# Moving small norm arithmetic to ScalarE and reordering the opening of a two-layer tower

### What is the reference?

```python
def _layernorm(x, eps=1e-05):
    m = jnp.mean(x, axis=-1, keepdims=True)
    v = jnp.var(x, axis=-1, keepdims=True)
    return (x - m) / jnp.sqrt(v + eps)

emb = concat([emb_table[ids], stft_feat @ proj_w.T + proj_b], -1)   # (2, 1024, 256)
x = emb + layernorm(emb)                     # a norm of gain 1 added to its input
n = layernorm(x) * gamma + beta
# per direction (forward, backward), DI = 512 channels, 16 states:
u, z = split(n @ in_w.T)
u = silu(causal_conv4(u) + conv_b)
low = u @ xproj_w.T                          # 16 ranks, 16 B, 16 C
dt = softplus(low[:, :16] @ dt_w.T + dt_b)
h_t = exp(dt * A) * h_{t-1} + dt * B_t * u   # a scan over time
y = (sum_n h * C + u * D) * silu(z)
x = x + y @ out_w.T
```

### Which lines change?

For groups 0, 1 and 3, `gain` and `shift` are made by ScalarE instead of VectorE, from a negated mean that ScalarE makes too. For groups 2 and 3 ScalarE makes the factors `rstd` as exp(-0.5 ln(variance + eps)) instead of a root on ScalarE and a reciprocal on VectorE; the loads of the root's table go. The addition to `resid` of group 1 moves from ScalarE to VectorE, behind the convolution; that of group 0 moves behind the second tap. All four taps come ahead of the four silus on ScalarE. On TensorE the embedding of group 2 comes ahead of the projection to `low`, whose four blocks are now in one piece ahead of the transposes of group 1. On ScalarE the exp of `a_neg`, the copy of `low` and the copy of group 1 stand in another order.

```diff
--- before.py
+++ after.py
@@ -132,6 +132,7 @@
         rstd = sb("rstd", [P, GROUPS, 2, GRP])
         gain = sb("gain", [P, GROUPS, GRP])
         shift = sb("shift", [P, GROUPS, GRP])
+        minus_mean = sb("minus_mean", [P, GROUPS, GRP])
         eps = sb("eps", [P, 2])
         psum = ctx.enter_context(nc.psum_tensor("psum", [P, 8, BANK], F32))
         bank = [psum[:, i, :] for i in range(8)]
@@ -257,6 +258,7 @@
         norm_step = sem("norm_step")
         std_ready = sem("std_ready")
         eps_ready = sem("eps_ready")
+        mean_negated = sem("mean_negated")
         coef_ready = sem("coef_ready")
         banks01_used = sem("banks01_used")
         banks23_used = sem("banks23_used")
@@ -800,15 +802,12 @@
             pe.wait_ge(second_half_copied, 1)
             for m in range(MI):
                 project_first_u(m, FIRST_U[m])
+            pe.wait_ge(banks01_used, 1)
+            embed(2, range(GRP))
             pe.wait_ge(dt_loaded, 16 * DT_LOADS)
-            project_x(0, (0,))
+            project_x(0)
             pe.wait_ge(banks23_used, 1)
             transpose_group(1, bank[2:4])
-            pe.wait_ge(banks01_used, 1)
-            embed(2, range(GRP))
-            project_x(0, (1,))
-            project_x(0, (2,))
-            project_x(0, (3,))
             project_dt(0, 0)
             pe.wait_ge(u_convolved, MI)
             transpose_group(2, bank[4:6])
@@ -1083,6 +1082,27 @@
                 act.activation(std[:, i, 1, :], meanvar[:, i, :, 1], ACT.Sqrt, scale=1.0 + EPS, bias=eps[:, 1:2])
                 act.activation(std[:, i, 0, :], meanvar[:, i, :, 1], ACT.Sqrt, bias=eps[:, 0:1]).then_inc(std_ready, 1)
 
+            def rstd_by_log(i):
+
+                act.wait_ge(norm_step, NORM_STEPS * (i + 1))
+                act.activation(std[:, i, 1, :], meanvar[:, i, :, 1], ACT.Ln, scale=1.0 + EPS, bias=eps[:, 1:2])
+                act.activation(std[:, i, 0, :], meanvar[:, i, :, 1], ACT.Ln, bias=eps[:, 0:1]).then_inc(std_ready, 1)
+                act.wait_ge(std_ready, i + 1)
+                act.activation(rstd[:, i, :, :], std[:, i, :, :], ACT.Exp, scale=-0.5).then_inc(rstd_ready, 1)
+
+            def flip_mean(i, count):
+                act.mul(minus_mean[:, i, :], meanvar[:, i, :, 0], -1.0).then_inc(mean_negated, 1)
+                act.wait_ge(mean_negated, count)
+
+            def find_coefs(i):
+
+                act.wait_ge(rstd_ready, i + 1)
+                act.activation(gain[:, i, :], rstd[:, i, 0, :], ACT.Identity, bias=1.0)
+                for p in range(GRP):
+                    ins = act.activation(shift[:, i, p:p + 1], minus_mean[:, i, p:p + 1], ACT.Copy,
+                                         scale=rstd[:, i, 0, p:p + 1])
+                ins.then_inc(coef_ready, 1)
+
             def add_norm(i, tiles, banks_used=None):
 
                 act.wait_ge(coef_ready, i + 1)
@@ -1193,29 +1213,29 @@
 
             act.wait_ge(eps_ready, 2)
             deviation(0)
+            flip_mean(0, 1)
+            find_coefs(0)
             act.wait_ge(norm_loaded, 16 * NORM_LOADS)
             copy_first_half()
             deviation(1)
-            add_norm(0, range(GRP), banks01_used)
+            flip_mean(1, 2)
             act.wait_ge(u_loaded, 16 * U_LOADS)
             tap_first_u(0, FIRST_U[0])
+            find_coefs(1)
             tap_first_u(1, FIRST_U[1])
+            add_norm(0, range(GRP), banks01_used)
+            tap_first_u(2, FIRST_U[2])
             act.preload_act_table_set("silu_and_others")
-            silu_first_u(0)
-            tap_first_u(2, FIRST_U[2])
-            add_norm(1, range(GRP), banks23_used)
-            silu_first_u(1)
             tap_first_u(3, FIRST_U[3])
-            silu_first_u(2)
-            copy_group(1, 2)
-            silu_first_u(3)
-            act.preload_act_table_set("sqrt_and_others")
-            act.wait_ge(low_cleared, 1)
-            copy_low(0)
-            deviation(2)
+            for m in range(MI):
+                silu_first_u(m)
             exp_tables()
             act.wait_ge(dt_loaded, 16 * DT_LOADS)
             act.activation(a_neg[:, :, :, :], a_neg[:, :, :, :], ACT.Exp).then_inc(a_exp, 1)
+            act.wait_ge(low_cleared, 1)
+            copy_low(0)
+            copy_group(1, 2)
+            rstd_by_log(2)
             soft_exp(0, 0)
             soft_log(0, 0)
             copy_group(2, 4)
@@ -1233,8 +1253,9 @@
                         soft_exp(0, 1)
                         soft_log(0, 1)
                     if i == 3:
-                        deviation(3)
-                        exp_tables()
+                        rstd_by_log(3)
+                        flip_mean(3, 3)
+                        find_coefs(3)
                     if i == 8:
                         copy_group(3, 6)
                     if i == 10:
@@ -1451,12 +1472,12 @@
                 dve.scalar_tensor_tensor(out=shift[:, i, :], in0=meanvar[:, i, :, 0], scalar=-1.0, in1=rstd[:, i, 0, :],
                                          op0=ALU.mult, op1=ALU.mult).then_inc(coef_ready, 1)
 
-            def add_norm(i):
+            def add_norm(i, banks_used):
                 dve.wait_ge(coef_ready, i + 1)
                 for p in range(GRP):
                     ins = dve.tensor_scalar(resid[:, GRP * i + p, :], embed_tile(i, p), gain[:, i, p:p + 1],
                                             shift[:, i, p:p + 1], ALU.mult, ALU.add)
-                ins.then_inc(banks01_used, 1)
+                ins.then_inc(banks_used, 1)
 
             def tiles_of(t, n):
                 return resid[:, t:t + n, :].rearrange("p t d -> p (t d)")
@@ -1485,21 +1506,19 @@
                                         bank[5].rearrange("p (t k n) -> p k t n", t=2, k=KD)[:, k],
                                         affine[:, 0, k:k + 1], affine[:, 1, k:k + 1], ALU.mult, ALU.add)
             ins.then_inc(second_half_copied, 1)
-            find_coefs(0)
             tile_stats(1, (2, 3))
             mean_var(1)
             invert_std(1)
             make_norm(1)
-            find_coefs(1)
             dve.wait_ge(u_loaded, 16 * U_LOADS)
             for m in range(MI):
                 convolve_first_u(m, FIRST_U[m])
+            add_norm(1, banks23_used)
             tile_stats(2, range(GRP))
             mean_var(2)
-            invert_std(2)
             make_norm(2)
             find_coefs(2)
-            add_norm(2)
+            add_norm(2, banks01_used)
             def finish_dt(c, pair):
                 dve.wait_ge(dt_soft, 3 * (PAIRS * c + pair + 1))
                 dt = dt_s[slot_of(c)][:, 2 * pair:2 * pair + 2, :]
@@ -1558,9 +1577,6 @@
                 if c == 0:
                     if i == 1:
                         finish_dt(0, 1)
-                    if i == 3:
-                        invert_std(3)
-                        find_coefs(3)
                 if c > 0:
                     if i == 5:
                         add_out(c - 1, 0, SIDE_A)
```

### Where does the old version spend its time?

The page is one execution under the profiler, slowest core; times in us unless marked ns, Lnnn a source line. Parts: engine busy times, 40 slices in busy tenths (PEclk is TensorE's granted clock), DMA queues, the critical chain, the costliest instruction groups (busy, mean ns, idle before and its releaser), DMA issues.

```text
span 1193.7 us, 13195 instructions
## 1 busy us (share of the span) xinstructions
PE 996.1 (83%) x4436; PEld 672.3 (56%) x4436; DVE 987.9 (83%) x1115; ACT 638.1 (53%) x1049; POOL 893.0 (75%) x419
## 2 busy tenths in 40 slices
PE   7679859986997799879968986997655688999998
PEld 5355547555655564665546554754554574656554
DVE  5888999899989989998999899989999985354131
ACT  3876764665467546655764566567634331323432
POOL 4599899889979998998899889969999743020000
PEclk8889868977996799789878987996786699999999
DMA  8235444445444454444454444434585200000011
GB/s 250 93 112 176 142 143 147 156 150 167 142 140 132 158 172 147 134 163 157 131 165 149 148 148 162 159 118 152 177 294 179 81 1 1 1 0 1 1 36 36
DMA packets 86031, 149.82 MB, mean 126 GB/s; under 512 B 12017, under 2 KB 17991, under 8 KB 85673
## 3 DMA queue, kind: packets, MB, share of 16 engines
q1 hardware_dynamic: 85132, 148.38, 37.8%
q10 hardware_dynamic: 832, 0.60, 0.2%
HBM read 146.33 MB, written 2.62 MB: 125 GB/s over the span
## 4 chain that ended last, share of the span: by engine, by line
PE 53%; DVE 20%; ACT 9%; issue 9%; POOL 4%; DMA 4%; SPq 1%; POOLq 0%; DVEq 0%; ACTq 0%
PE psum L701 16%; PE psum L770 11%; DVE psum L1523 10%; PE psum L1038 5%; PE psum L746 4%; DVE state L1530 4%; DMA b_bc<-bc_scratch 4%; DVE state L1523 3%; ACT psum L1191 3%; PE psum L965 3%; PE psum L941 2%; POOL state L564 2%; PE psum L1013 2%; PE psum L928 2%; PE psum L709 2%
## 5 line engine op out<-in xcount | busy, mean ns | idle before, releaser
L564 POOL TENSOR_TENSOR state<-dtu,b_bc 128x1024 f32<-128x1024 f32 x255 | 595.1, 2367 | 12.0 <-PE psum L770 11.7
L770 PE MATMUL psum<-ident,state 128*128 128x128 f32 x2048 | 326.4, 320 | 160.6 <-DVE state L1530 145.8
L770 PEld LDWEIGHTS psum<-ident,state 128*128 128x128 f32 x2048 | 287.5, 167 | 256.2 <-DVE state L1530 132.1
L1191 ACT ACTIVATE psum<-dt,a_neg 128x512 f32<-128x512 f32 x512 | 332.9, 683 | 175.9 <-DVE state L1530 133.4
L583 POOL TENSOR_TENSOR state<-state,c_bc 128x1024 f32<-128x1024 f32 x88 | 208.2, 2366 | 47.1 <-issue 19.8
L1523 DVE TENSOR_TENSOR_SCAN psum<-psum,carry,state 128x512 f32<-128x512 f32 x168 | 206.0, 1272 | 8.4 <-ACT psum L1191 8.4
L1523 DVE TENSOR_TENSOR_SCAN psum<-psum,state 128x512 f32<-128x512 f32 x168 | 195.8, 1211 | 18.5 <-ACT psum L1191 15.9
L1530 DVE TENSOR_TENSOR state<-psum,c_bc 128x1024 f32<-128x1024 f32 x168 | 205.6, 1224 | 5.3
L701 PE MATMUL psum<-normT,fold_w 128*128 128x512 f32 x448 | 201.4, 592 | 0.0
L701 PEld LDWEIGHTS psum<-normT,fold_w 128*128 128x128 f32 x448 | 80.5, 190 | 81.1 <-issue 81.1
L1523 DVE TENSOR_TENSOR_SCAN state<-psum,carry,state 128x512 f32<-128x512 f32 x88 | 107.8, 1267 | 4.3 <-ACT psum L1191 4.3
(11 more groups left out here) (137 smaller groups left out, 1084.0 us busy)
## 6 DMA issues: line engine op xcount, KB each, us to landing
b_bc<-bc_scratch SPq DMA_DIRECT2D x256, 256.0 KB, 3.6
c_bc<-bc_scratch SPq DMA_DIRECT2D x256, 256.0 KB, 3.6
w<-in_w SPq DMA_DIRECT2D x2, 1024.0 KB, 7.7
out<-resid SPq DMA_DIRECT2D x8, 256.0 KB, 2.2
conv_bc<-in_f_conv_w SPq DMA_DIRECT2D x1, 1024.0 KB, 9.3
conv_bc<-in_b_conv_w SPq DMA_DIRECT2D x1, 1024.0 KB, 9.0
proj_w<-in_proj_w SPq DMA_DIRECT2D x1, 654.5 KB, 5.7
ids<-in_ids SPq DMA_DIRECT2D x2, 256.0 KB, 5.9
```

The source lines that it names most:

```text
L564: pool.tensor_tensor(state[:, n % RING, :, :], dtu_s[slot_of(c)][:, 2 * pair:2 * pair + 2, :], b_bc[:, r, :].unsqueeze(1).to_broadcast([P, ...
L770: mm = pe.matmul(y_block(t, m2), state[:, n % RING, m2, t * P:(t + 1) * P], ident[:, :], is_transpose=True, start=(opens and t % 2 == 0 an ...
L1191: act.activation(banks[:, m2, :], dt_s[slot_of(c)][:, m, :], ACT.Exp, scale=a_neg[:, d, q, m:m + 1]).then_inc(decay_ready, 1)
```

### What were the times without the change?

| | |
|---|---|
| median of 3 runs | 1199.65 us (1197.28 to 1202.25) |
| the profiled execution | 1195.48 us, span 1193.7 us |
| TensorE (PE) busy | 996.1 us, 83% |
| VectorE (DVE) busy | 987.9 us, 83% |
| ScalarE (ACT) busy | 638.1 us, 53% |
| GpSimd (POOL) busy | 893.0 us, 75% |
| ScalarE's table loads | 32 of 1283 ns, 41.1 us |
| the first exponentials of the scan (ScalarE) begin | 51.05 us |
| the first scan (VectorE) begins | 53.01 us |

### Faster or slower?

New time over old: 0.9955, so close to no change.

The changed kernel took 1192.50 us (median of 11 runs, 1190.56 to 1194.13) against 1196.74 us of the kernel before, run beside it (11 runs, 1194.99 to 1202.78). The medians differ by 4.2 us. The ratio of the means is 0.9955, with a 95% interval of 0.9939 to 0.9971: about 0.45%, or 5 us, faster. The forecast was 1197.8 us, with a range of 1193 to 1202.5 us: 1.8 us less than the 1199.65 us that three runs of the kernel before had given.

A forecast was written before the change was run, and what follows sets the result against it. The first 75 us were taken as bound by one chain of short steps across engines. First scan 1.5 to 1.7 us earlier (1.4 included), plus 0.3 us: about 1.8 of 1199.65 us, so 1197.8 us, range 1193 to 1202.5.

The forecast's parts named there:

- The convolution starts near 28.1 us: Opening: with the factors on ScalarE, the first convolution starts near 28.1 us, where VectorE sat in a gain until 30.22.
- The taps become the limit, so only 1.4 of 2.1 us are won; the convolution ends near 37.8 us: Opening: last tap at about 35.5 us on ScalarE, convolution ending near 37.8 instead of 39.2 us; minus 1.4 us.
- The table load that the logarithm makes needless brings softplus forward, to 43.2 us, where it waits for dt's projection: Opening, ScalarE: without a 1.28 us load, softplus starts at 43.2 instead of 44.92 us, waiting for dt's projection.
- Group 3's loads and VectorE's instructions leave the scan, worth 0.3 us: First scan units: two table loads and VectorE's group 3 gain and shift leave; ScalarE waits there anyway, 0.3 us allowed.
- A gain at the front arrives once, as a shift: Behind the first 75 us the scan stage keeps its pace, so a front gain arrives once; sum about 1.8 us.
- The strongest way to slower is that TensorE runs at the lower clock: Opening: group 1's copy and additions delay softplus, TensorE idles at lower clock, costing some 4 us: 1203.5 us.

### Why was the prediction wrong?

The forecast was a gain of 1.8 us, to 1197.8 us; measured were 1192.50 us against 1196.74 us, 4.2 us by the medians, and that is below the range, which began at 1193 us.

The main cause of the gain is that VectorE no longer makes gain and shift from two SBUF operands while GpSimd works, in two places.

- In the opening. The gain of group 1, four numbers, took 3.01 us, up to the end of GpSimd's fold (30.23 beside 30.21 us), with the convolution behind it. With only the factors of groups 0 and 1 moved to ScalarE the first finished dt came 2.24 us sooner, as much as with the whole change (2.19 us), and the kernel took 1195.31 us, a ratio of 0.9986. With this part alone taken out of the changed kernel it took 1194.92 us, 2.2 to 3.0 us more than two kernels of the same session that had it.
- In the scan. Gain and shift of group 3 held VectorE for over 3 us in front of the fifth unit. In all four kernels that keep them there the median of the mean granted clock is 0.869 or 0.870; in all six without them it is 0.875 to 0.879. Put back alone into the changed kernel, they took the clock from 0.878 to 0.870, and the kernel took 1195.30 us against 1192.50 us; these were different sessions, and against a kernel of its own session (two table loads added, gain and shift on ScalarE) it was 1.7 us. The ratios, 0.9965 and 0.9955, have intervals that overlap.

The steps of the prediction, one by one:

- "The convolution starts near 28.1 us": right, 27.93.
- "The taps become the limit, so only 1.4 of 2.1 us are won; the convolution ends near 37.8 us": this term was mis-sized. The last tap was done at 34.44 instead of the forecast 35.5, the twelve steps ran for 8.99 us without a gap, and the convolution ended at 36.92. From the same starting point 2.0 us were won there and 2.2 us at the finished dt. Of these only 1.0 us was left at the first scan, for which 1.5 to 1.7 us were forecast, and 1.7 us at TensorE's first sums of states, since group 3's embedding ran at half the clock and VectorE waited 1.34 us behind it. So the forecast of the opening came near what reached the scan by luck, with one term too small and a wait left out.
- "The table load that the logarithm makes needless brings softplus forward, to 43.2 us, where it waits for dt's projection": softplus did come sooner, at 42.09 us, behind ScalarE's own instructions and not behind the projection (done at 41.79 us), but this part of the change is worth nothing that the runs show. With the root of group 2 and its load put back alone, the first dt was finished at the same distance, 30.58 us, and the kernel took 1192.76 us. Nor was the new order: the old order with the new arithmetic took 1191.89 us.
- "Group 3's loads and VectorE's instructions leave the scan, worth 0.3 us": this step failed. It was right for the loads, which hide in ScalarE's wait (two loads added back: 1193.56 us), and right that the chain through the gate doesn't pass through VectorE's stall. (One row was misread there: what begins at 67.88 us is the gate's projection itself, not sums of states.) It overlooked that the stall delays unit 4's sums and leaves TensorE idle for 1.85 us, and that the granted clock, lower in most runs of every kernel that keeps the stall, goes with it. With the whole of group 3's part put back the kernel took 1196.50 us at a clock of 0.869.
- "A gain at the front arrives once, as a shift": this failed too. In the two traces the lead was 1.67 us at TensorE's first sums of states, 3.06 us behind the gate's projection, which TensorE ran at the full clock (3.45 us) instead of half (4.52 us), and 4.49 us at the end. At a clock of 0.877 or more the changed kernel took 1192.1 us and the kernel before 1195.0 us, 2.8 us apart; the kernel before often runs at a lower clock (25 of 77 runs at 0.867 or less, 1200.8 us), and the changed one never did in 11 runs. How much of the gain is shift and how much clock isn't shown: at 0.868 to 0.872 the kernel before took 1195.9 us (33 runs), and with groups 0 and 1 alone moved, the opening 2.2 us shorter, still 1195.6 us (8 runs).
- "The strongest way to slower is that TensorE runs at the lower clock": the clock did matter, with the opposite sign, as it was higher after the change.

What stays open is how a stall of 3 us at 65 us lowers the clock. The traces place the difference between 80 and 200 us: 0.86 in the kernel before, 0.84 with the whole of group 3's part put back, 0.93 in the changed kernel; from 200 to 960 us all three have 0.84. They don't show by which steps the stall leads to it. The one trace with gain and shift of group 3 put back alone has the stall and TensorE's idle time, yet 0.93 from 80 to 200 us, and it took 1190.8 us. Most of these kernels have runs of both kinds; what changes is how often. That each of the two parts alone makes the kernel faster lies at the edge of the noise (0.9986 and 0.9984, both intervals reach just past 1).

### What carries over to other kernels?

A tiny VectorE instruction that takes microseconds is waiting for something: compare its end with the end of the neighbour's instruction, and if it reads two SBUF operands while GpSimd reads SBUF, give it to ScalarE. Look for such stalls at every place where the same line runs, not only on the chain that ended last. Where TensorE's clock moves between runs, set the medians beside the mean granted clock of each run, or a shift and a change of clock are taken for one another; and see which clock the profiled execution had before it is taken for the typical one.

### What was not expected of the hardware?

The same stall took 3.01, 2.30 and 2.08 us in three executions, since GpSimd's folding, which waits for a DMA, began at 16.63, 15.89 and 15.97 us. The kernel before, one unchanged program, has runs from 1194.4 to 1208.0 us, and its mean granted clock, 0.863 to 0.878, goes with them: 1200.8 us at 0.867 and less, 1196.2 us between, 1195.0 us at 0.877 and more.
